# Five hot tables instead of seven in a DLRM kernel's first chunk, and its last chunk's MLP run whole

## What was changed

At the head: HOT[0] is 5 instead of 7, so chunk 0 has two hot tables fewer and gathers 21 tables for each of its two tiles instead of 19; tables 5 and 6 join those loaded in period 0 and split in period 1 (five instead of three). Three high parts instead of two are made before the loop, and in it each is made three tables ahead; the copy of the dense features of chunk 0 moves from ahead of the loop into slot 5. TensorE's wait for the split MLP weights moves from the start of period 3 to the first MLP item. At the end: period 15 has the same MLP slots as other odd periods, so that the last two first-layer items of chunk 6 come behind the loop, between the steps of the last gram matrix; these steps alternate between two PSUM banks. The MLP of chunk 7 is done for both tiles at once (256 columns for each matmul instead of 128), first the dense part for all four output blocks, then one K tile of z after another, each with its own wait for its load, its copy and its subtraction.

```diff
@@ -31,7 +31,7 @@
 NTILE = CHUNKS * TILES
-HOT = (7,) + (NH,) * (CHUNKS - 1)
+HOT = (5,) + (NH,) * (CHUNKS - 1)
 Q0 = min(HOT)
@@ -103,13 +103,12 @@
 MLP_EVEN = {2: (2, "h1", 2), 5: (2, "h1", 3)}
-MLP_LAST = {0: (2, "h2", 0), 1: (2, "h2", 1), 3: (2, "y", 0), 5: (1, "h1", 0), 7: (1, "h1", 1), 9: (1, "h1", 2),
-            11: (1, "h1", 3)}
 MLP_ORDER = (("h1", 0), ("h1", 1), ("h1", 2), ("h1", 3), ("h2", 0), ("h2", 1), ("y", 0))
...
 W_PERIOD, W_AT = 2, {1: 0, 3: 1, 5: 2, 7: 3, 9: 4, 11: 5}
-LATE_PERIOD, LATE_AT = 1, {2: 7, 5: 8, 8: 9}
-LATE_LOAD_AT = {7: 7, 9: 8, 11: 9}
+LATE_PERIOD, LATE_AT = 1, {2: 5, 4: 6, 6: 7, 8: 8, 10: 9}
+LATE_LOAD_AT = {4: 5, 6: 6, 8: 7, 10: 8, 11: 9}
+HEAD_DENSE_SLOT = 5
 W_LOAD_AT = {3: 0, 4: 1, 6: 2, 7: 3, 9: 4, 10: 5}
@@ -129,7 +128,7 @@
     c, t = divmod(T, TILES)
-    items = MLP_LAST if T == NTILE - 1 else MLP_ODD if t else MLP_EVEN
+    items = MLP_ODD if t else MLP_EVEN
     if s in items:
@@ -188,10 +187,12 @@
         y_row = sb("y_row", [1, CHUNK])
-        y_sb = sb("y_sb", [NTILE - TILES, P])
 
...
         h2_stage = h2[:, :, :].rearrange("p k s -> p (k s)")
+
+
+        y_sb = dense_x[0:NTILE - TILES, 0:P]
 
@@ -255,6 +256,9 @@
         y_ready = sem("y_ready")
+        last_z_loaded = [sem(f"last_z_loaded_{k}") for k in range(ZK)]
+        last_z_hi_ready = sem("last_z_hi_ready")
+        last_z_ready = sem("last_z_ready")
         last_h1_done = sem("last_h1_done")
@@ -281,15 +285,12 @@
 
-            return ps_m[:, h - 1, :] if T == NTILE - 1 and h in (1, 2) else ps_g
+            return ps_xt[:, 1, :] if T == NTILE - 1 and h % 2 == 1 else ps_g
 
         def last_acc(i):
-            return (ps_m, ps_xt)[i // 2][:, i % 2, 0:CHUNK]
+            return (ps_hot, ps_xt)[i // 2][:, i % 2, 0:CHUNK]
 
         def mlp_bank(u, what, i):
-            if u == CHUNKS - 2 and what != "h1":
-
-                return ps_hot[:, i, 0:CHUNK] if what == "h2" else ps_hot[:, 0, CHUNK:2 * CHUNK]
             return ps_m[:, (len(MLP_ORDER) * u + MLP_ORDER.index((what, i))) % 2, :]
@@ -322,7 +323,7 @@
                               z_dram[T % 2, :, place:place + step * (count - 1) + 1:step, :].rearrange("j f g -> f j g")
-                              ).then_inc(z_loaded[T % 2], 16)
+                              ).then_inc(last_z_loaded[k] if T == NTILE - 1 else z_loaded[T % 2], 16)
                 at += count
@@ -371,12 +372,12 @@
             store_g(NTILE - 1)
-            for k in range(ZK - 1):
+            for k in range(ZK):
                 load_z(sp, NTILE - 1, k)
...
             sp.wait_ge(y_sb_ready, 1)
-            sp.dma_start(first.rearrange("(k p) o -> k (p o)", p=P), y_sb[:, :]).then_inc(stored, 16)
-            sp.wait_ge(y_row_ready, TILES)
+            sp.dma_start(first.rearrange("(k p) o -> k (p o)", p=P), y_sb).then_inc(stored, 16)
+            sp.wait_ge(y_row_ready, 1)
             sp.dma_start(last.rearrange("(a s) o -> a (s o)", a=1), y_row[:, :]).then_inc(stored, 16)
@@ -446,10 +447,10 @@
                         pe.wait_ge(g_zero, 1)
-                if GSTEPS * T + h > 0 and gram_bank(T, h) is ps_g:
-                    pe.wait_ge(gram_in_g, GSTEPS * T + (h if T < NTILE - 1 or h == 0 else 1))
-                if T == NTILE - 1 and h == 1:
-                    pe.wait_ge(h1_ready, M1 * (CHUNKS - 1))
+                if T == NTILE - 1 and h > 0:
+                    pe.wait_ge(gram_in_g, GSTEPS * T + h - 1)
+                elif GSTEPS * T + h > 0:
+                    pe.wait_ge(gram_in_g, GSTEPS * T + h)
                 for i in range(GG):
@@ -467,6 +468,9 @@
                 if what == "h1":
+                    if u == 0 and i == 0:
+                        pe.wait_ge(w_ready, W_ITEMS)
+                        pe.wait_ge(ones_ready, 1)
                     if i == 0:
@@ -499,46 +503,40 @@
 
-            def last_dense(t):
-                if t == 0:
-                    pe.wait_ge(zd_ready, LC + 1)
-                    pe.wait_ge(gram_in_g, GSTEPS * NTILE)
-                else:
-                    pe.wait_ge(last_h1_ready, M1)
+            def last_dense():
+                pe.wait_ge(zd_ready, LC + 1)
+                pe.wait_ge(gram_in_g, GSTEPS * NTILE)
                 for i in range(M1):
                     cols = slice(i * P, (i + 1) * P)
-                    three_passes(last_acc(i)[:, half(t)], w1_hi[:, ZK, cols], w1_lo[:, ZK, cols],
-                                 z_hi[:, ZK, half(t)], z_lo[:, ZK, half(t)], True, False)
-
-            def last_h1(t):
-                pe.wait_ge(z_ready, TILES * LC + t + 1)
-                for i in range(M1):
-                    cols = slice(i * P, (i + 1) * P)
-                    for k in range(ZK):
-                        r = ZROWS[k]
-                        last = three_passes(last_acc(i)[:, half(t)], w1_hi[0:r, k, cols], w1_lo[0:r, k, cols],
-                                            z_hi[0:r, k, half(t)], z_lo[0:r, k, half(t)], False, k == ZK - 1)
-                    last.then_inc(last_h1_done, 1)
-
-            def last_h2(t):
-                if t == 0:
-                    pe.wait_ge(h2_ready, M2 * LC)
-                    pe.wait_ge(y_ready, LC)
+                    three_passes(last_acc(i), w1_hi[:, ZK, cols], w1_lo[:, ZK, cols], z_hi[:, ZK, :], z_lo[:, ZK, :],
+                                 True, False)
+
+            def last_h1():
+                pe.wait_ge(z_ready, NTILE - 1)
+                for k in range(ZK):
+                    pe.wait_ge(last_z_ready, k + 1)
+                    r = ZROWS[k]
+                    for i in range(M1):
+                        cols = slice(i * P, (i + 1) * P)
+                        last = three_passes(last_acc(i), w1_hi[0:r, k, cols], w1_lo[0:r, k, cols], z_hi[0:r, k, :],
+                                            z_lo[0:r, k, :], False, k == ZK - 1)
+                        if k == ZK - 1:
+                            last.then_inc(last_h1_done, 1)
+
+            def last_h2():
                 for i in range(M2):
...
                         if i == 0:
-                            pe.wait_ge(last_h1_ready, M1 * t + k + 1)
-                        last = three_passes(ps_hot[:, i, half(t)], w2_hi[:, k, cols], w2_lo[:, k, cols],
-                                            h1_hi[:, k, half(t)], h1_lo[:, k, half(t)], k == 0, k == M1 - 1)
+                            pe.wait_ge(last_h1_ready, k + 1)
+                        last = three_passes(ps_m[:, i, 0:CHUNK], w2_hi[:, k, cols], w2_lo[:, k, cols],
+                                            h1_hi[:, k, :], h1_lo[:, k, :], k == 0, k == M1 - 1)
                     last.then_inc(last_h2_done, 1)
 
-            def last_y(t):
-                if t > 0:
-                    pe.wait_ge(y_row_ready, t)
+            def last_y():
                 for i in range(M2):
-                    pe.wait_ge(last_h2_ready, M2 * t + i + 1)
-                    last = nc.tensor.matmul(ps_row[0:1, half(t)], w3_sb[:, i:i + 1], h2[:, i, half(t)],
+                    pe.wait_ge(last_h2_ready, i + 1)
+                    last = nc.tensor.matmul(ps_row[0:1, 0:CHUNK], w3_sb[:, i:i + 1], h2[:, i, :],
                                             start=i == 0, stop=i == M2 - 1)
@@ -547,15 +545,12 @@
                 pieces = pieces_of(T)
-                if T == W_PERIOD + 1:
-                    pe.wait_ge(w_ready, W_ITEMS)
-                    pe.wait_ge(ones_ready, 1)
                 for s in range(slots(T)):
                     if s in pieces:
-                        c, q, part = pieces[s]
+                        cc, q, part = pieces[s]
                         if T == 0 and part == 0 and q + 1 < HOT[0]:
                             hi_to_psum(q + 1)
-                        hot_piece(c, q, part)
+                        hot_piece(cc, q, part)
                     if T > 0 and s in GRAM_AT:
@@ -564,20 +559,21 @@
                         hi_to_psum(LATE_AT[s - 1])
-            for h in range(GSTEPS):
-                gram(NTILE - 1, h)
-            mlp_item(CHUNKS - 2, "h2", 0)
-            mlp_item(CHUNKS - 2, "h2", 1)
-            last_dense(0)
-            mlp_item(CHUNKS - 2, "y", 0)
-            last_h1(0)
-            last_h2(0)
+            gram(NTILE - 1, 0)
+            gram(NTILE - 1, 1)
+            mlp_item(LC - 1, "h1", 2)
+            gram(NTILE - 1, 2)
+            gram(NTILE - 1, 3)
+            mlp_item(LC - 1, "h1", 3)
+            mlp_item(LC - 1, "h2", 0)
+            mlp_item(LC - 1, "h2", 1)
+            last_dense()
+            mlp_item(LC - 1, "y", 0)
+            pe.wait_ge(y_ready, LC)
             nc.tensor.transpose(ps_g[0:NTILE - TILES, 0:P], y_all[:, :], ident[:, :]).then_inc(y_turned, 1)
-            last_dense(1)
-            last_y(0)
-            last_h1(1)
-            last_h2(1)
-            last_y(1)
+            last_h1()
+            last_h2()
+            last_y()
 
@@ -641,23 +637,27 @@
 
-            def last_h1(t):
+            def last_z():
+                T = NTILE - 1
```

(89 more changed lines are left out.)

## The program it belongs to

```python
e = jnp.stack([tbl_0[ids[:, 0]], ..., tbl_25[ids[:, 25]]], axis=1)          # 2048 x 26 x 128
all_vecs = jnp.concatenate([r_dense_proj[:, None, :], e], axis=1)           # 27 vectors
inter = jnp.einsum('bnd,bmd->bnm', all_vecs, all_vecs)[:, rows, cols]       # rows < cols: 351 pairs
h = jnp.concatenate([r_dense_proj, inter, r_dense_proj], axis=1)            # 607 wide
h = jnp.maximum(h @ W_top1 + b_top1, 0.0)                                   # 607 -> 512
h = jnp.maximum(h @ W_top2 + b_top2, 0.0)                                   # 512 -> 256
y = h @ W_top3                                                              # 256 -> 1
```

## Baseline

| | us |
|---|---|
| median of 3 runs (lowest to highest) | 388.09 (386.56 to 388.37) |
| the profiled execution's own time | 385.96 |
| its span in the profile | 384.2 |
| PE (TensorE) busy | 347.4 (90%) |
| POOL (GpSimd) busy | 250.1 (65%) |
| DVE (VectorE) busy | 245.8 (64%) |
| ACT (ScalarE) busy | 164.6 (43%) |
| chain that ended last | PE 85%, DVE 4%, DMA 4%, ACT 3%, issue 2% |

### Its profile

The page is one execution under the profiler, slowest core; times in us unless marked ns, Lnnn a source line. Parts: engine busy times, 40 slices in busy tenths (PEclk is TensorE's granted clock), DMA queues, the critical chain, the costliest instruction groups (busy, mean ns, idle before and its releaser), DMA issues.

```text
span 384.2 us, 14269 instructions
## 1 busy us (share of the span) xinstructions
PE 347.4 (90%) x6379; PEld 327.9 (85%) x6379; DVE 245.8 (64%) x288; ACT 164.6 (43%) x330; POOL 250.1 (65%) x270
## 2 busy tenths in 40 slices
PE   1475799959999999999999899999999999996988
PEld 0475688958999999999999799999999999986987
DVE  4556959994867778577858486668757794422210
ACT  2323464562435443454346343544445334644211
POOL 5777477777777777777777777677767776730000
PEclk9979999996999999999999999999999999999975
DMA  7984968462634445363636253545435353321200
GB/s 192 254 183 102 247 196 239 114 141 66 174 85 124 119 127 126 108 136 102 146 98 143 69 157 97 129 112 136 118 101 141 109 134 93 79 83 19 64 1 0
DMA packets 50366, 46.70 MB, mean 122 GB/s; under 512 B 30641, under 2 KB 42176, under 8 KB 50306
## 3 DMA queue, kind: packets, MB, share of 16 engines
q1 hardware_dynamic: 38624, 21.21, 22.0%
q0 software_dynamic: 8384, 17.19, 18.2%
q10 hardware_dynamic: 3298, 7.40, 7.1%
HBM read 38.68 MB, written 7.09 MB: 119 GB/s over the span
## 4 chain that ended last, share of the span: by engine, by line
PE 85%; DVE 4%; DMA 4%; ACT 3%; issue 2%; SPq 1%; ACTq 0%
PE ps_hot L418 40%; PE ps_g L456 13%; PE ps_xt L439 8%; PE ps_m L461 6%; PE ps_m L462 6%; PE ps_m L463 6%; DMA dense_x<-dense_t 4%; DVE onehot L745 2%; PE ps_m L429 1%; ACT tab_hi L673 1%; PE ps_hot L461 1%; PE ps_hot L463 1%; PE ps_hot L462 1%; ACT X L598 1%; PE ps_m L495 1%
## 5 line engine op out<-in xcount | busy, mean ns | idle before, releaser
L400 POOL DMA_INDIRECT rows<-tbl,idx_sb x262 | 249.2, 951 | 89.3 <-issue 77.5
L745 DVE TENSOR_TENSOR onehot<-ids_b,ps_row 125x1024 fp32r<-125x1024 int32 (+1 forms) x175 | 195.5, 1153 | 33.7 <-PE ps_hot L418 26.2
L418 PE MATMUL ps_hot<-onehot,tab_hi 125*128 125x256 f32 x658 | 115.5, 296 | 2.0 <-DVE onehot L745 2.0
L418 PE MATMUL ps_hot<-onehot,tab_lo 125*128 125x256 f32 x658 | 108.7, 285 | 0.0
L418 PEld LDWEIGHTS ps_hot<-onehot,tab_hi 125*128 125x128 f32 x658 | 93.0, 194 | 4.6 <-DVE onehot L745 2.4
L418 PEld LDWEIGHTS ps_hot<-onehot,tab_lo 125*128 125x128 f32 x658 | 92.7, 194 | 0.0
L608 ACT COPY X<-ps_xt 128x512 f32<-128x512 f32 (+1 forms) x66 | 44.1, 668 | 48.4 <-PE ps_xt L439 48.1
L456 PE MATMUL ps_g<-X 128*27 128x27 f32 x3968 | 54.3, 194 | 9.8 <-issue 3.7
L456 PEld LDWEIGHTS ps_g<-X 128*27 128x27 f32 x3968 | 44.6, 106 | 21.3 <-issue 5.4
L598 ACT COPY X<-ps_hot 128x256 f32<-128x256 f32 x77 | 53.5, 694 | 14.5 <-PE ps_hot L418 13.8
L615 ACT COPY G<-ps_g 128x216 f32<-128x216 f32 x62 | 21.1, 340 | 75.4 <-PE ps_g L456 74.1
(11 more groups left out here) (70 smaller groups left out, 247.2 us busy)
## 6 DMA issues: line engine op xcount, KB each, us to landing
ids_b<-ids_rows SPq DMA_DIRECT2D x77, 128.0 KB
z_dram<-G SPq DMA_DIRECT2D x16, 432.0 KB, 2.7
rows<-tbl,idx_sb POOLq DMA_INDIRECT x262
tab_raw<-tbl ACTq DMA_DIRECT2D x7, 448.0 KB
z_raw<-z_dram SPq DMA_DIRECT2D x47, 52.0 KB
tab_raw<-tbl ACTq DMA_DIRECT2D x3, 560.0 KB
dense_x<-dense_t SPq DMA_DIRECT2D x8, 128.0 KB
w_raw<-w_pairs ACTq DMA_DIRECT2D x3, 256.0 KB, 3.5
```

The costliest lines, as they stand in the source:

```text
L400: pool.indirect_dma_start(rows[:, k % RS, i, :], None, cold_tables[q], bass.IndirectOffsetOnAxis(ap=idx_sb[:, T, q - Q0:q - Q0 + 1], axis= ...
L418: last = nc.tensor.matmul(acc, w[0:KP, K0[q] + k, :], onehot[0:KP, n % OH, k - k0, :], start=(k == 0 and w is tab_hi), stop=(k == KT[q] - ...
L745: nc.vector.tensor_tensor(onehot[0:KP, n % OH, 0:k1 - k0, :], ids_b[0:KP, tn % IDS:tn % IDS + 1, :].broadcast_to([KP, k1 - k0, CHUNK]), ps ...
```

## Timing with the edit

New time over old: 0.9622, so faster.

| | before | after |
|---|---|---|
| median of the runs taken together (lowest to highest), us | 388.23 (386.56 to 389.28) | 373.28 (372.84 to 374.03) |
| ratio to before, 95% interval | | 0.9622 (0.959 to 0.9655) |
| the profiled execution's own time, us | 385.96 | 373.61 |
| its span, us | 384.2 | 371.8 |

The medians are 15.0 us apart, the two profiled executions 12.4 us: the one of before (385.96 us) took less time than any of the four runs in the table. Everything read from the two traces has to add up to 12.4, not to 15.

A forecast was written before the change was run, and what follows sets the result against it. GpSimd and TensorE set the pace together; after the change the gathers become the bound. From 388 us, 8.5 at the head and 11 in the tail give 368.5, rounded down to 368 us, range 361 to 376.

The forecast's parts named there:

- 11 at the end: Tail behind the last turn: 9 to 13 us gained from 36.3 us before, 11 taken.
- a shorter idle might spare it: End of the tail: shorter idle may spare the low clock, so 368.5 was rounded to 368; half clock adds about 4.
- TensorE should catch up with GpSimd, and the gathers become the bound: Head and loop: waits and two tables' matmuls removed, last turn near 339.5 us instead of 347.93, 8.5 us gained.
- the forecast had 336: GpSimd's end: near 340 us, less about 9 us of waits, plus 4 x 1.25 us of gathers, 336 us.
- the forecast had about 3: From GpSimd's end to the last turn: about 3 us until the rows are turned.
- the trade of two hot tables for four gathers: Chunk 0: two tables' matmuls removed from TensorE, gathers become 266, costing GpSimd 4 x 1.25 us.
- The weights awaited at the start of period 3: TensorE's idle time of about 5 us from 70 to 90 us, put down to this wait, which the change removes.
- Forecast 23 us from the last turn: The whole tail after the change, from last turn to end: 23 us, where it took 36.3 before.
- From the turn to the store: Tail's first part: turn and gram with one item about 5.6 us, eviction 0.4.
- From the store to the end: Tail's second part: store 2.9, loads and landing 4.8, split 0.8, last K tile 1.4, eviction 0.9, 24 matmuls 2.9, rest 3.3.
- last K tile 1.4, first-layer eviction 0.9: Tail behind the split: the last K tile takes 1.4 us, then the first-layer eviction 0.9 us, before 24 matmuls.
- The way to the other side: Four gathers and five late splits delay everything, low clock covers the tail: 391 us; chance of slower 0.03.

## Afterwards

### Why the forecast held in size, and where its steps failed

The forecast was 368 us, 361 to 376; 373.28 was measured, so its sign and its range held. It put the gain at 19.5 us, 8.5 of it at the head and 11 at the end; 15.0 was measured, little of it at the head (0.6 us in the two traces, 2.8 with the head alone). Part of the fit at the end is luck: the chain of waits that it added up there is not the one that set the time.

**The main cause: behind the last store of G, TensorE had 12.7 us less to do.** From this store to the end the kernel took 29.8 us before and 17.0 after. TensorE was the bound in both: it waited 1.35 us there before and 0.25 us after. The traces split the 12.7 us, by the starts of TensorE's instructions, like this:

| | us |
|---|---|
| chunk 7's first two layers for both tiles at once, 72 matmuls instead of 144 | 7.4 |
| the clock, at its lower level for the last of them before | 5.7 |
| the first tile's four last matmuls and the idle time behind them, gone | 2.0 |
| against it: the moved first-layer item, and what stands between chunk 6's work and the z work | -2.3 |

At full clock a matmul of 256 columns is followed by the next after 0.12 us, one of 128 columns after 0.11 us, so doing both tiles at once halves the number of matmuls at almost the same price for each. Less 0.3 us, by which the store itself came later, these 12.7 us are the 12.4 between the two profiled executions. With the new end alone the kernel took 376.15 us against 389.09 (ratio 0.9678); with the new head alone 386.28 (ratio 0.9924). No run took the 256 columns alone, so the 7.4 us are read from the traces and not from an experiment.

**The low clock was 5.7 us of it, and it hung on the idle time.** The forecast said that a shorter idle might spare it. In the kernel before, ScalarE worked in order through the first tile's MLP and copied the second tile's z only at 367.59 us, 13.1 us behind the store at 354.45. TensorE had work of the first tile for all but the last of this time, so the late copy cost it little directly:

```profile
368.74 0.33 PE L461 MATMUL ps_m<-z_hi,w_hi 117*128 117x128 f32 x1 [1.35 <-DVE z_lo L753]
```

But behind four short matmuls and these 1.35 us the granted clock fell to 0.50, and of the 60 matmuls that were left all but the first five ran at the 1.2 GHz level, 25 in 5 us. With 14 matmuls put into that gap, and nothing else changed, the clock stayed at 1.00, 47 matmuls took 5 us, and the stretch from z's copy to the end took 10.95 us instead of 16.6 (one profiled execution of each). The Trainium skill, "TensorE: Matmul & The Clock Gate", section "What's actually happening", says that the low clock is the default state and that activity releases it. The fall behind idle time agrees with that; the release doesn't show here, as TensorE was busy 13.36 of the 13.4 us from 368.7 us on, and the clock stayed low to the end.

**The step that failed is the head: "TensorE should catch up with GpSimd, and the gathers become the bound", 8.5 us.** GpSimd's waits for TensorE did go, from 9.2 to 1.8 us, but its gathers and the gaps between them took 6.8 us more, so it ended at 339.4 us, 0.7 earlier than before, where the forecast had 336. From there to the last turn TensorE needed 5.3 us, where the forecast had about 3. So the last turn came 3.2 us earlier (347.93 to 344.75), and about 2.6 of them are the two first-layer items moved behind the loop (from tile 14 to tile 15 it took 13.0 us instead of 15.6). What the head gained was 5.9 us at tile 0, 0.9 at tile 1, 0.6 at tile 14. The forecast priced the trade of two hot tables for four gathers as 5 us of GpSimd's time, and as matmuls saved. It left out three things:

- The two tables were not a burden in chunk 0, they were what TensorE and VectorE had to do while the rows came. With five, the hot work is over at 30 us, and GpSimd issues one gather each 1.25 us, so TensorE waits 6.81 us for the rows of one batch and VectorE stands idle for 16 us. The timelines of PE and DVE in the kernel after, with the idle time before each in brackets:

```profile
36.92 1.33 PE L440 MATMUL ps_xt<-ident,rows 128*128 128x128 f32 x5 [6.81 <-DMA rows<-tbl,idx_sb]
...
47.66 1.22 DVE L814 TENSOR_TENSOR tab_lo<-tab_raw,ps_m 125x1024 fp32r<-125x1024 f32 x1 [15.96 <-PE ps_m L430]
```

- The splits of these two tables went to period 1, which has one-hot matrices for chunk 1 as well. They start only at 47.66 us, and from there to the end of the period VectorE is busy 14.28 of 15.84 us; before it was 12.23 of 16.74 us from 47.66 us on. The period takes 23.8 us instead of 18.7.
- Period 1 has to wait for more rows, and they land late. Four gathers more ahead of its end are 5 us, and TensorE waits for rows three times in this period (1.16, 0.85 and 1.48 us). The gathers of the batch at 36.92 us were issued by 29.1 us. The DMA share was 0.97 and 0.94 in the stretches from 25 to 35 us, with late tables loading beside the gathers. The Trainium skill, "DMA: Bandwidth & Descriptors", section "SWDGE vs HWDGE vs iDMA", says that each DMA engine takes turns between its internal queues, those that GpSimd's transfers feed and those of the other engines' transfers. That fits with gathers which are late beside table loads, but no run here changed the loads alone, so it isn't shown.

The chip priced it: with seven hot tables and all else of the change kept, the kernel took 365.6 us (ratio 0.9409), 7.7 us less. Adding only the four gathers to that gave 368.1 us. Leaving only the four gathers out of the changed kernel, so that it lacks the lookups of two tables in chunk 0, gave 368.6 us, with tile 1 still at 62.1 us. So the gathers and the late tables each hold period 1 at 62 us, where it could end at 57.3.

**Why the loop did not make up for it.** From tile 3 to tile 14 the kernel took 226.0 us before and 227.6 after, 20.7 us for each tile, while 16 gathers of 1.25 us need 20.0. From 100 us to the last turn TensorE never waited for rows in either trace, so it sets the pace there, and time lost in the first two periods is handed on to the end.

**The weights awaited at the start of period 3.** The forecast put about 5 us of idle time down to it. The waits of before name 3.2 us for the split of the weights, and 1.7 us between 70 and 100 us for a one-hot matrix and a copy of ScalarE. After the change the 3.2 us are gone, but in their place stand 1.5 us with no releaser shown and 1.3 us for another of ScalarE's copies, beside 1.8 us as before; from tile 2 to tile 3 it took 22.5 us instead of 23.2.

**The end, term by term.** Forecast 23 us from the last turn, measured 27.05 (before 36.3).

- From the turn to the store: 6 us forecast, 10.0 measured. This is the term that was mis-sized. TensorE stood 2.41 us in the middle of a gram step (the profile shows nothing that it waited for), then ran at a granted clock of 0.60 from 350 to 352.5 us. The trace of before has such a stop of 1.93 us at the same stage, and the forecast had no term for it.
- From the store to the end: 17.0 us forecast and 17.0 measured, but by another chain. The forecast let the store, the loads, the copies and the split hold back TensorE until the last K tile of z, which then stood alone. In fact the z was there in time. The third K tile was copied 6.9 us behind the store (7.7 forecast) and split by 362.27 us, while TensorE, held until then by the last item of chunk 6 (VectorE took its result at 360.72 us, then split the first K tile), began the first K tile only at 361.22 us and came to the third at 364.17. The timelines of PE and DVE in the kernel after:

```profile
360.93 0.28 PE L573 MATMUL ps_g<-ident,y_all 128*14 128x128 f32 x1 [0.25 <-DVE y_all L780]
361.22 0.36 PE L462 MATMUL ps_hot<-z_hi,w_hi 117*128 117x256 f32 x1
...
364.17 0.28 PE L462 MATMUL ps_hot<-z_hi,w_hi 118*128 118x256 f32 x1
...
361.98 0.29 DVE L786 TENSOR_TENSOR z_lo<-z_raw,z_hi 128x128 fp32r<-128x128 f32 x1 [0.64 <-ACT z_hi L644]
```

So the forecast's "last K tile 1.4, first-layer eviction 0.9" were 3.4 us of TensorE's work from the split on, with no wait for an eviction, and the earlier copy paid for the difference. That the two sums agree is luck; that 24 matmuls took 2.9 us and the rest 3.2 (2.9 and 3.3 forecast) is not.

**The way to the other side.** It said that four gathers and five splits delay everything, and the low clock covers the whole tail. The first half came true in part: they took back nearly all that the head had won. Of the second, only the stretch from 350 to 354 us came true; from 355 us on the clock was at 1.00.

### What to carry to other kernels

Work that an engine does while it would otherwise wait for data is free; before it is moved to a later period, look what the engines do in the time that it leaves, and how full the period is that gets it. Where two engines keep nearly the same pace (20.7 against 20.0 us for a tile here), what is lost early is hardly made up later: 7.8 us lost by tile 3, against seven hot tables, were 10.3 at tile 14. So the whole chain from the first load to the end of the second period has to be priced, not one engine's sum. In a tail, count the matmuls of the engine that is busy from the last store on before you count the waits: here half the matmuls were worth 7.4 us. A short wait of a busy engine can cost more than its length: here 1.35 us of idle time cost 5.7 us more in clock.

### What the runs showed of the hardware

- A gap in which TensorE was idle for 1.35 us, behind four short matmuls, cost 5.7 us afterwards, by the clock alone: 55 of 60 matmuls ran to the end of the kernel at the lower level, though TensorE was fully busy (13.36 of 13.4 us). The length of a gap alone doesn't decide it. A gap of 1.93 us at 351.4 us in the same trace didn't bring the clock down, nor did one of 2.19 us with five hot tables and no extra gathers; one of 2.26 us with seven hot tables did (granted clock 0.50 in the 2.5 us from 341 us on), and so did the 2.41 us in the kernel after.
- TensorE stopped for 2.41 us two matmuls before the end of a gram step of tile 15, at a place where the program has no wait. With the new end and the old head it stopped for 2.53 us 30 matmuls before a step's end, with seven hot tables for 2.26 us at such a place, with seven hot tables and the four gathers only for 0.84 us, 47 before a step's end: the place and the length change when the instructions ahead change. From 347 to 350 us the DMA view of the kernel after shows one packet in all (queue and kind: packets, MB, share of 16 engines):

```profile
q8 instruction: 1, 0.02, 2.7%
```

The Trainium skill, "Runtime: NRT & Kernel Launch", section "Instruction fetch mechanics", says that an engine's instruction memory is refilled block by block, by DMA, and that this is mostly hidden. A stretch of very short matmuls (128 in 1.3 us here) may be where it isn't. The time of the packet fits, but no run tried it, so this is argued and not shown.
